# A macaron transformer layer: the seven products of a block in another order, a feed-forward tile ahead of the first attention, set-up reordered

## What was changed

The order of the seven products changes from 1, 2, 6, 5, 7, 3, 4 to 4, 2, 1, 5, 6, 3, 7, with the waits and additions that follow from it. The first block's last feed-forward tile (f1, tile 3) is issued ahead of the first attention instead of behind it, and in that block alone the latents of block 1 and product 3 trade places with their neighbours on all engines. In the set-up the first two norms of x stand behind the first quarter of the weight sums instead of ahead of it, and B11 is split before B12 is copied.

```diff
--- before.py
+++ after.py
@@ -36,9 +36,9 @@
 
 
 
-SEVEN = ((1, "A11", "B11", True), (2, "A12", "B21", True), (6, "S2", "T2", False),
-         (5, "S1", "T1", True), (7, "S3", "T3", False), (3, "S4", "B22", False),
-         (4, "A22", "T4", True))
+SEVEN = ((4, "A22", "T4", True), (2, "A12", "B21", True), (1, "A11", "B11", True),
+         (5, "S1", "T1", True), (6, "S2", "T2", False), (3, "S4", "B22", False),
+         (7, "S3", "T3", False))
 
 A_ORDER = ("A11", "A12", "A22", "S1", "S3", "S2", "S4")
 B_ORDER = ("B11", "B21", "B22", "T1", "T3", "T2", "T4")
@@ -338,11 +338,11 @@
                     pe.wait_ge(a_ex, i + 1)
                 return ub[k % 2]
 
-            def ffn(which, t):
+            def ffn(which, t, halves=(0, 1)):
                 k3 = 1 if which == "f1" else 3
                 buf = t1 if which == "f1" else t23
                 pe.wait_ge(d_t[k3][t % 2], 16 * (t // 2 + 1))
-                for h in range(2):
+                for h in halves:
                     k = GROUP[(which, t, h)]
                     group_room(k)
                     for low in range(2):
@@ -517,6 +517,7 @@
             norms(0)
             scores(0, 0)
             ffn("f1", 2)
+            ffn("f1", 3)
 
             for n in range(NBLK):
                 attend(n)
@@ -525,23 +526,26 @@
                         ffn("f1", 2 * n + 2 + t)
                     for t in range(2):
                         ffn("f2", 2 * n - 2 + t)
-                elif n == 0:
-                    ffn("f1", 3)
-                else:
+                elif n == LAST:
                     ffn("f2", 2 * n - 2)
                 row_sums(n)
+                behind(n, 4)
+                behind(n, 2)
                 behind(n, 1)
-                behind(n, 2)
-                behind(n, 6)
-                if n < LAST:
+                if 1 <= n < LAST:
                     latents(n + 1)
                 behind(n, 5)
-                behind(n, 7)
+                behind(n, 6)
+                if n == 0:
+
+                    latents(1)
+                    behind(0, 3)
                 if n < LAST:
                     norms(n + 1)
                     scores(n + 1, 0)
-                behind(n, 3)
-                behind(n, 4)
+                if n:
+                    behind(n, 3)
+                behind(n, 7)
             for t in range(2 * LAST - 1, 2 * LAST + 2):
                 ffn("f2", t)
 
@@ -560,7 +564,7 @@
                 elif k == 2:
                     ve.wait_ge(v_group, GROUP[("f1", t, 1)] + 1)
                 else:
-                    ve.wait_ge(v_group, GROUP[("m", t // 2, 4 if t % 2 else 3)] + 1)
+                    ve.wait_ge(v_group, GROUP[("m", t // 2, 7 if t % 2 else 3)] + 1)
                 for h in range(2):
                     ve.bn_stats(bst[k][:, 6 * h:6 * h + 6], xt(t, h)).then_inc(v_bn[k], 1)
                 ve.wait_ge(v_bn[k], 2 * t + 2)
@@ -619,10 +623,10 @@
 
                 k = GROUP[("m", n, number)]
                 ve.wait_ge(p_group, k + 1)
-                if number == 1:
+                if number == 4:
                     ve.wait_ge(v_rz, n + 1)
                     ve.wait_ge(g_bd, 2 * n + 2)
-                before = {2: 1, 3: 6, 4: 7, 7: 5}
+                before = {1: 2, 3: 6, 7: 5}
                 if number in before:
                     ve.wait_ge(v_group, GROUP[("m", n, before[number])] + 1)
                 for u, h in ADDED[number]:
@@ -657,7 +661,8 @@
                 low_quarter(n, "S3")
 
             def attended_sum_4(n):
-                low_quarter(n, "S2")
+                if n:
+                    low_quarter(n, "S2")
                 ve.wait_ge(v_zl, 7 * n + 6)
                 ve.tensor_sub(a_temp("S4"), a_bank("A12"), a_temp("S2")).then_inc(v_s, 1)
 
@@ -712,16 +717,16 @@
                 ve.tensor_sub(b_part(ml, what, m), src, b_part(mh, what, m)).then_inc(v_ml, 1)
 
             def weight_sums_13(m):
+                ve.wait_ge(a_mh, 7 * m + 1)
                 ve.wait_ge(a_cb, m + 1)
-                ve.wait_ge(a_mh, 7 * m + 1)
                 if m:
                     ve.wait_ge(a_mh, 7 * m)
                     ve.wait_ge(v_ml, 7 * m)
                 ve.tensor_sub(b_temp(m, 0), b_temp(m, 1), b_bank(m, "B11")).then_inc(v_t, 1)
+                low_part(m, "B11")
                 ve.wait_ge(p_prod, 4 * m + 4)
                 ve.wait_ge(v_t, 4 * m + 1)
                 ve.tensor_sub(b_temp(m, 1), b_bank(m, "B22"), b_temp(m, 1)).then_inc(v_t, 1)
-                low_part(m, "B11")
                 low_part(m, "B21")
                 low_part(m, "B22")
 
@@ -772,11 +777,12 @@
                                   acc[:, 0:NCH * R].rearrange("p (c r) -> p c r", c=NCH),
                                   wcat[:, :].rearrange("p (c r) -> p c r", c=NCH)[:, :, 0:R]
                                   ).then_inc(v_wcl, 1)
+            weight_sums_13(0)
+            weight_sums_24(0)
             first_norm(0)
             first_norm(1)
-            for m in range(2):
-                weight_sums_13(m)
-                weight_sums_24(m)
+            weight_sums_13(1)
+            weight_sums_24(1)
             ve.wait_ge(v_bacc, NCH)
             ve.wait_ge(a_bh, 1)
             ve.tensor_sub(pl[:, :], bp[:, :], ph[:, :]).then_inc(v_bl, 1)
@@ -802,12 +808,14 @@
             score_bias(0)
             low_exponentials(0, 0)
             weight_sums_13(3)
+            add_group("f1", 2, 0)
             weight_sums_24(3)
-            add_group("f1", 2, 0)
             add_group("f1", 2, 1)
             statistics(2, 2)
             normalised(2)
+            add_group("f1", 3, 0)
             low_keys(2)
+            add_group("f1", 3, 1)
 
             def reciprocals(n):
                 ve.wait_ge(p_sum, n + 1)
@@ -816,7 +824,7 @@
             for n in range(NBLK):
                 i, t = n % BPB, 2 * n
                 if n:
-                    add_product(n - 1, 4)
+                    add_product(n - 1, 7)
                     if n < LAST:
                         statistics(1, t + 3)
                 if i >= 1:
@@ -839,15 +847,17 @@
                     low_exponentials(n, j)
                 low_quarters(n)
                 if n == 0:
-                    add_group("f1", 3, 0)
+                    statistics(2, 3)
+                    reciprocals(0)
+                    add_product(0, 4)
+                    normalised(3)
+                    add_product(0, 2)
                     attended_sums_13(0)
+                    low_keys(3)
                     attended_sum_2(0)
-                    add_group("f1", 3, 1)
+                    low_quarter(0, "S2")
                     attended_sum_4(0)
                     low_quarter(0, "S4")
-                    statistics(2, 3)
-                    normalised(3)
-                    low_keys(3)
                 elif n == LAST:
                     add_group("f2", t - 2, 0)
                     attended_sums_13(n)
@@ -880,27 +890,34 @@
                     attended_sum_4(n)
                     low_quarter(n, "S4")
                     add_group("f2", t - 1, 1)
-                reciprocals(n)
-                add_product(n, 1)
-                add_product(n, 2)
+                if n:
+                    reciprocals(n)
+                    add_product(n, 4)
+                    add_product(n, 2)
                 if n + 2 <= LAST:
                     statistics(1, t + 4)
-                add_product(n, 6)
+                add_product(n, 1)
                 if n + 2 <= LAST:
                     low_centred(1, t + 4)
-                if n < LAST:
+                if 1 <= n < LAST:
                     join_latents(n + 1)
                     low_latents(n + 1)
                 add_product(n, 5)
-                if n < LAST:
+                if 1 <= n < LAST:
                     score_bias(n + 1)
-                add_product(n, 7)
+                add_product(n, 6)
+                if n == 0:
+                    join_latents(1)
+                    low_latents(1)
+                    add_product(0, 3)
+                    score_bias(1)
                 if n < LAST:
                     low_exponentials(n + 1, 0)
-                add_product(n, 3)
+                if n:
+                    add_product(n, 3)
             t = 2 * LAST + 1
             statistics(3, t - 1)
-            add_product(LAST, 4)
+            add_product(LAST, 7)
             low_centred(3, t - 1)
             statistics(3, t)
             low_centred(3, t)
@@ -941,7 +958,7 @@
                     if what == "A11":
                         ac.wait_ge(p_z, pair0(n) + n % BPB + 1)
                         if n:
-                            ac.wait_ge(p_group, GROUP[("m", n - 1, 4)] + 1)
+                            ac.wait_ge(p_group, GROUP[("m", n - 1, 7)] + 1)
                     if what[0] == "S":
                         ac.wait_ge(v_s, 4 * n + SUMS[what])
                     src = a_bank(what) if what[0] == "A" else a_temp(what)
@@ -1002,7 +1019,7 @@
```

(19 more changed lines are left out.)

## The computation

```python
# per core: x is (4, 2048, 1024) float32
x = x + 0.5 * (layernorm(x) @ sign(weight).T)
h = layernorm(x)
latent = h @ W_basis.T                      # (.., 64), queries and keys alike
v = (h @ W_v.T + b_v)                       # 16 heads of 64
att = softmax(causal(latent @ latent.T / 8))
x = x + (att @ v, heads joined) @ W_o.T + b_o
x = x + 0.5 * (layernorm(x) @ sign(weight).T)
```

## Baseline

| | |
|---|---|
| median of 3 runs | 2439.61 us (2437.86 to 2929.98) |
| the profiled execution: its time, its span | 2439.7 us, 2438.1 us |
| TensorE busy | 2406.2 us, 99% of the span |
| TensorE weight load / VectorE / ScalarE / GpSimd busy | 60% / 60% / 26% / 21% |
| shares of the chain of waits: TensorE / VectorE / DMA | 95% / 2% / 1% |
| granted TensorE clock, mean of each core | 0.996 |

### Its profile

The page is one execution under the profiler, slowest core; times in us unless marked ns, Lnnn a source line. Parts: engine busy times, 40 slices in busy tenths (PEclk is TensorE's granted clock), DMA queues, the critical chain, the costliest instruction groups (busy, mean ns, idle before and its releaser), DMA issues.

```text
span 2438.1 us, 43342 instructions; the slowest of 8 cores (2433.3 to 2438.1 us)
## 1 busy us (share of the span) xinstructions
PE 2406.2 (99%) x15388; PEld 1472.8 (60%) x15388; DVE 1463.5 (60%) x2462; ACT 625.5 (26%) x926; POOL 503.2 (21%) x465
## 2 busy tenths in 40 slices
PE   8979999999999999999999999999999999999999
PEld 4445556765745566557755555676575556665774
DVE  6667665565477655654557766555547765565544
ACT  4322222222222222222212222222222222221221
POOL 0122212121212122212212221212112221221220
PEclk9989999999999999999999999999999999999999
DMA  8314333242144434331324433324214433332122
GB/s 245 73 27 96 80 86 70 44 87 61 27 105 95 79 70 87 78 70 27 87 61 90 94 85 80 74 40 87 61 27 109 98 72 70 87 84 64 29 51 53
DMA packets 423076, 183.56 MB, mean 75 GB/s; under 512 B 403025, under 2 KB 403153, under 8 KB 422866
## 3 DMA queue, kind: packets, MB, share of 16 engines
q1 hardware_dynamic: 421536, 180.39, 33.2%
q10 hardware_dynamic: 1330, 0.40, 0.1%
HBM read 46.54 MB, written 33.55 MB: 33 GB/s over the span
## 4 chain that ended last, share of the span: by engine, by line
PE 95%; DVE 2%; DMA 1%; issue 1%; ACT 0%; SPq 0%; DVEq 0%; POOL 0%; ACTq 0%; POOLq 0%
PE gb L350 35%; PE zb L434 10%; PE zb L437 10%; PE zb L439 10%; PE gb L367 8%; PE gb L371 8%; PE gb L369 8%; PE ub L382 2%; PE ub L407 1%; PE ub L406 1%; PE zb L307 1%; PE zb L309 1%; PE zb L308 1%; DMA x_sb<-wo_t 1%; DMA t<-st 1%
## 5 line engine op out<-in xcount | busy, mean ns | idle before, releaser
L350 PE MATMUL gb<-sgn,t 128*128 128x512 fp8e4 x4096 | 890.6, 379 | 3.5 <-DMA t<-st 1.9
L350 PEld LDWEIGHTS gb<-sgn,t 128*128 128x128 bf16 x4096 | 399.0, 98 | 480.2 <-issue 6.1
L434 PE MATMUL zb<-ph,hst 128*128 128x256 bf16 (+1 forms) x2304 | 604.2, 267 | 6.5 <-DVE ml L712 6.5
L437 PE MATMUL zb<-pl,hst 128*128 128x256 bf16 (+1 forms) x2304 | 604.2, 267 | 0.0
L439 PE MATMUL zb<-ph,hst 128*128 128x256 bf16 (+1 forms) x2304 | 602.5, 267 | 0.0
L1116 POOL TENSOR_TENSOR rs<-ve,mhalf 128x1 f32<-128x1 f32 x192 | 140.5, 732 | 1078.1 <-DVE ve L572 1076.8
L367 PE MATMUL gb<-mh,zh 128*128 128x512 bf16 x896 | 340.4, 380 | 9.7 <-DVE x_sb L630 9.7
L369 PE MATMUL gb<-ml,zh 128*128 128x512 bf16 x896 | 340.3, 380 | 0.0
L371 PE MATMUL gb<-mh,zl 128*128 128x512 bf16 x896 | 340.3, 380 | 0.0
L630 DVE SCALAR_TENSOR_TENSOR x_sb<-gb,rz,x_sb 128x512 f32<-128x512 f32 x256 | 188.7, 747 | 161.1 <-PE gb L371 117.6
L615 DVE SCALAR_TENSOR_TENSOR x_sb<-gb,rs,x_sb 128x512 f32<-128x512 f32 x256 | 191.0, 747 | 116.3 <-PE gb L350 115.3
(11 more groups left out here) (141 smaller groups left out, 1892.4 us busy)
## 6 DMA issues: line engine op xcount, KB each, us to landing
x_sb<-x_in SPq DMA_DIRECT2D x64, 512.0 KB, 3.7
y_out<-x_sb SPq DMA_DIRECT2D x64, 512.0 KB, 3.8
x_sb<-wo_t SPq DMA_DIRECT2D x5, 512.0 KB, 7.7
x_sb<-wv_n SPq DMA_DIRECT2D x5, 512.0 KB, 8.8
st<-w_t SPq DMA_DIRECT2D x4, 512.0 KB, 6.8
x_sb<-w_t SPq DMA_DIRECT2D x4, 512.0 KB, 5.7
t<-st SPq DMA_TRANSPOSE x128, 4.4
st<-wo_t SPq DMA_DIRECT2D x2, 512.0 KB, 10.2
```

What stands on the lines that cost most here:

```text
L350: done = pe.matmul(gb[k % 2][:, :], chunk(buf, t, c, low), sgn[:, c * C + h * 512:c * C + (h + 1) * 512], start=(low == 0 and c == 0), sto ...
L434: pe.matmul(out, keys(2 * j + kt, 0, c), ph[:, cols], start=(first and c % 4 < 2), stop=False, skip_group_check=True)
L437: pe.matmul(out, keys(2 * j + kt, 0, c), pl[:, cols], start=False, stop=False, skip_group_check=True)
```

## Expected

TensorE was taken to bound the kernel nearly everywhere, so only idle stretches around the first attention and the low clock behind them could be won: 2439.6 less 5, plus 1.5, about 2436 us, range 2429 to 2442.

## Measured

New time over old: 1.005, so close to no change.

The changed kernel takes 2452.29 us (median of 6 runs) against 2440.52 us for the kernel before beside it: ratio 1.005, 95% interval 1.0037 to 1.0063. It is slower by half a per cent, 12 us. That median is 2436.2 us before (128 cores of 18 executions made beside the experiments; 2435.65 us in the profiled one) and 2446.6 us after (40 cores of 6 executions): +10.4 us. The slowest core adds the rest.

A forecast was written before the change was run, and what follows sets the result against it.

The forecast's parts named there:

- The set-up step: Set-up: the 2.1 us wait for the first low part goes, but is given back ahead of the first feed-forward tile.
- The waits of the first block: Around the first attention: of 15.8 us of TensorE waits some 15 come back, each shorter; 4 to 6 us won, mostly clock.
- the 5 us: Old first block: low clock costs about 3 us in the first attention and an estimated 2 us behind the 9.3 us wait.
- The 4 to 6 us: First block: the gain expected, mostly from the clock, as some 15 of 15.8 us of waits come back.
- The loop: Main loop: the double addition moves next to the block's start, costing under 1 us in all.
- the prediction's way to 2489 us: Every block: late double addition delays the exponentials by 1.6 us, 31 times; chance of slower by over 2% 0.01.
- The tail's 0.75 us: Kernel's tail: 0.75 us, named beside the loop's under 1 us for the double addition.

## Looking back

### Why the prediction was wrong

The prediction was 2436 us, within 2429 to 2442; the kernel took 2452.29 us and got slower by 12 us instead of faster by 4.

**The main cause of the measured outcome is the new place of the first two norms of x in the set-up.** With only these put back in the changed kernel, the median core span fell from 2446.6 to 2441.65 us, half of the 10.4 us lost; with the whole set-up put back it was 2441.45 us. The set-up alone, added to the kernel before, cost 6.65 us. The norms had stood where VectorE would otherwise idle 4 to 6 us ahead of the first finished product; behind the first quarter of the weight sums their 8.9 us, together with a load that queues behind them, delay the second quarter's last low part by 10 us on the slowest core. TensorE waits 4.4 to 7.4 us for it, and then runs the first feed-forward tiles partly at the low clock.

**The set-up step failed.** It said that the 2.1 us wait won for the first low part is given back ahead of the first feed-forward tile, so that the set-up comes out even. The mechanism (later norms, transposes and sign loads) was named, but its size was put at no more than the gain. Measured: the first tile starts at a median of 80.5 us instead of 75.6, and the two tiles take about 16.5 us instead of 14.2, so the work behind starts 7.4 us later. Two prices were missed: VectorE's idle 4 to 6 us, which nothing fills any more, and the clock. Issuing the two sign loads ahead of the transposes took back 2.5 us of the span.

**The waits of the first block were right; what they do to the clock was not.** The prediction had the 15.8 us of waits come back as about 15 in smaller pieces: second half of the tile 3.5, low quarters of the attended rows 4, the product of S2 (one of the sums of their quarters) 4, small ones 3. Measured were 1.05 and 2.46, then 2.88, then 4.67, and 1.54, 0.17 and 3.02 us: 15.8 us, to the tenth what it had been. It took the low clock of the old first block to cost 5 us, and reckoned 4 to 6 us of that won. The opening (first scores to the end of block 1's attention) took 68.0 to 69.6 us on the 22 full-clock cores profiled with the old first block (median 69.3), and 68.0 to 73.3 us on the 30 with the new one (median 70.7).

What the clock costs there can be estimated: the granted clock over TensorE's busy time tells how much of that time ran at the lower level, 1.2 GHz, and half of it is lost. With the old first block it is 3.1 to 5.1 us (median 4.8), so the 5 us were sound; with the new one it is 2.4 to 7.7 us (median 5.3), so at the median nothing was won. Without this share the opening is 64.5 to 65.1 us on all 22 cores and 65.4 to 65.7 us on 29 of the 30 (the last, with 13.9 us of waits, has 63.7). The spread between cores is thus the clock's: the second half of the early tile, 16 matmuls, took 3.6 us on some cores and 5.3 us on others, and block 1's attention 9.4, 11.0 or 12.2 us. S2's 12 matmuls took 4.1 to 5.3 us on the cores of the changed kernel, so all of them paid there; at full clock, with 0.22 us from one start to the next, an estimate is 2.75 us. The prediction counted that a shorter wait drops the clock less; here seven waits in place of two left it low, while TensorE was busy, for 4.9 us on one core and 15.4 us on another.

Another 0.9 us is in neither the waits nor the clock. An estimate that fits: each wait ends a run of matmuls that otherwise overlap (they start 0.22 us apart and one takes 0.38), so five more waits cost some 0.8 us. No run tests it.

The mean granted clock of a stretch hides this, as these rows show (length; PE, PEld, DVE, ACT, POOL busy; PEclk, DMA share, GB/s). They are the opening on the slowest core before, and on the slowest and another core of the changed kernel. A low clock in idle time costs nothing: the first two have the same mean clock and are 3.2 us apart.

```profile
115.02:184.56 69.54, 53.77 (x328) 31.70 (x326) 48.16 (x78) 19.54 (x31) 16.84 (x15) 0.88 0.14 28
```

```profile
122.13:194.88 72.75, 56.96 (x328) 32.00 (x326) 47.71 (x82) 20.61 (x32) 17.79 (x16) 0.88 0.18 35
121.29:189.26 67.97, 52.16 (x328) 29.98 (x326) 46.60 (x78) 19.47 (x31) 17.26 (x15) 0.95 0.15 29
```

This stretch cost 1.4 us at the median and up to 4 on a core. By the median spans of all runs, the new first block on top of the new order costs 3.1 us (2441.45 less 2438.35); that is a remainder, as the new first block was never run on the kernel before by itself, and its size is known only as some 1.4 to 3 us. A kernel's time is its slowest core, and the wider spread goes with a kernel that lost 12 us where its median core lost 10.4. The 4 to 6 us that this block was to win did not come.

By the Trainium skill, page "TensorE: Matmul & The Clock Gate", section "What's actually happening", the clock is gated by how busy the array has lately been, to one of two levels, and the gate's look runs free of the kernel's own start. The traces agree as far as they go: S2's product ran at a granted clock of 0.50, the lower level, after 4.67 us of idle time, and in the changed kernel the eight cores, with 15.8 to 16.3 us of waits each, gave openings from 68.0 to 72.8 us. No run here moves the waits alone against the gate, so that this phase is what sets a core's share was not tested.

**The loop was under-sized.** Under 1 us was given to the double addition (the last product of a block now goes to two half tiles, 1.41 us instead of 0.75) next to the next block's start. With only the order of the products changed, the kernel's median core lost 2.15 us, and the stretch behind the opening grew by 2.4 to 2.6 us. Of this 1.6 us are waits at the three later starts of a sequence and 0.5 us a wait in one further block; in the other blocks no new wait shows, which is also why the delay of every block's exponentials, the prediction's way to 2489 us, didn't come.

**The tail's 0.75 us did not come.** The wait ahead of the last two tiles is 1.45 us after and 1.46 before.

The whole loss can be read in two ways. By the parts, in median core spans and taken away one after another, it is the set-up 5.15, the first block 3.1 and the order of the products 2.15; these add up to 10.4 by construction, and the set-up added alone cost 6.65, so the sizes depend on what is taken first. By the stretches of the profiled executions, as means of the eight cores, the changed kernel reaches its first score matmul 6.5 us later, takes 1.2 us longer for the opening and 2.3 us longer behind it, together the 10.0 us between the mean spans of 2435.7 and 2445.7 us. Both put the set-up first.

### What to carry to other kernels

Before an operation is moved out of a helper engine's order, look at what the engine would do in its old place. Where the two norms stood, VectorE would have idled for 4 to 6 of their 8.9 us, and the rest cost TensorE a wait of 2 us; behind the first sums all 8.9 us stand in the way. Look also at what stands behind them in every in-order queue, here two loads that did not depend on them. When a wait of TensorE is cut into several, count the low clock behind each piece, over all cores, and not only the idle time. And compare the clock over busy time, as its mean over a stretch counts idle time too.

### What the runs showed of the hardware

The wait time of the first block was nearly equal on the full-clock cores of the changed kernel, 15.8 to 16.3 us, and yet the stretch took up to 4.8 us more on one core than on another. Less half of the time that TensorE was busy at the lower clock, it took 65.4 to 65.6 us on all eight, so the difference is the clock's to within 0.2 us.
